# The second layer's loop: the same stages in another sequence on every engine

## The chip, the cores and the metric

The kernel runs on one core of one Trainium2 chip. The metric is the device time of one execution in microseconds (us).

## What is computed

A decoder of two layers over 64 batches of 128 tokens, 256 channels each, in float32. Each layer is a self-mixing block, a cross-attention to a context and a feed-forward block, each behind a normalisation and added to the running row `x`. The change touches only the second layer up to its gate:

```python
x = x + _L1_attn_ref(_layernorm(x), ...)              # rms norm, q k v, 16 heads on 4 k/v heads, s + s @ w_o
x = x + _L1_xattn_ref(_layernorm(x), ctx_1024, ...)   # one head of 256, keys and values from the context
x = x + _L1_ffn_ref(_layernorm(x), ...)               # 8 experts, the best 2 of each token, and a shared one
```

## The kernel before

The rows of `x` stay on the chip for all 64 batches (`x_res`). The phase "layer1" runs one batch per step through some 50 stages. There is no scheduler: each engine executes its own instruction list in the order in which its function `step(i)` is written, and waits on semaphores that other engines raise. `pipeline(eng, lag, step)` writes out the first `lag + 1` steps, makes a hardware loop of the steps up to 63, and writes out the last `lag`. A stage that is written with `b = i - k` works on batch `i - k` in step `i`, so that a step mixes several batches.

The stages of one batch `b`, by their prefix:

- `s_`, the self-attention: `s_head` and `s_tanh` (the end of the layer before), `s_join` (adds to `x` and takes the row's statistics), a reciprocal root on GpSimd (`inverse_root`), `normed("s")`, `s_transpose`, copies into a high and a low part (`s_hi`, `lo`), `s_project` (q, k, v), `s_rotary`, `s_values`, `s_turn_qk`, `s_heads`. Then the 16 heads in four groups of four: `scores` (two groups at a time, 0 and 1), `maximum`, `exponents`, `turn` (transposes the exponents), `take` or `take_by_vector` (copies them back), `values`, and the inverse sums: `inverse`, `turn_inverse`, `take_inverse`, `normalise`. At the end the output projection: `s_ohi`, `lo("s_o")`, `s_out`, `s_residual` (with the next statistics).
- `d_`, the cross-attention: `normed("d")`, `d_transpose`, `d_project`, `d_heads`, `d_scores`, `d_maximum`, `d_exp`, `d_turn`, `d_values`, `d_residual` (with the gate's statistics); GpSimd adds a bias (`add_bias`).
- `g_`, the gate: `g_norm`, `g_transpose`, `g_logits`.

A statistics stage is four VectorE instructions in a row, of which the last (line 309) lets GpSimd raise the variance to the power -0.5 (line 291); `normed` waits for that result. Beside the batches, a strip of the experts' weights is loaded per step, copied by ScalarE (`weights_high`) and subtracted by GpSimd (`weights_low`). SyncE's queue issues three loads per step, also in written order.

Where buffers are single, a stage waits for the reader before it: `d_project` of a batch writes the bank that `d_residual` of the batch before reads, `scores` of groups 2 and 3 writes the banks that `exponents` of groups 0 and 1 read, and `s_values` overwrites what `values` reads.

In the last steps VectorE also takes the first pieces of the choice of experts (`early_choice`, four pieces, one after each of its last steps).

Of the kernel before, what the change touches and what calls it, by code (L numbers as in the profile page):

```python
# [26 lines left out]
P = 128  # L27
D = 256
# [19 lines left out]
ds = bass.ds  # L48
# [76 lines left out]
def decoder(nc, args, xo_dram, cum_dram, table, out):  # L125
# [4 lines left out]
    with ExitStack() as stack:  # L130
# [1409 lines left out]
        with phase("layer1") as block:  # L1540
            @block.sync
            def _(e):
                e.dma_start(dbv_row, dbv).then_inc(S["l1_bias"], 16)

                def load_output(b):
                    if past(b): e.wait_ge(S["s_u"], b)
                    e.dma_start(s_xo_, tile(xo_dram, b)).then_inc(S["s_xo"], 16)

                def load_weights(b):
                    if past(b): e.wait_ge(S["w2_lo"], b)  # L1550
                    e.dma_start(w_piece, experts_in[b] if isinstance(b, int) else experts_in[ds(b, 1)].rearrange("o p n -> p (o n)"))\
                        .then_inc(S["w2_load"], 16)

                def load_context(b):
                    if past(b): e.wait_ge(S["d_vmm"], b)
                    e.dma_start(d_ctx_, tile(ctx, b)).then_inc(S["d_ctx"], 16)

                def step(i):
                    b = i
                    if live(b):  # L1560
                        load_output(b)
                    b = i - 3
                    if live(b):
                        load_context(b)
                    b = i - 2
                    if live(b):
                        load_weights(b)

                pipeline(e, 3, step)
                e.wait_ge(S["s_proj"], NB)  # L1570
                e.dma_start(t_table, table[:, C_END:R_END]).then_inc(S["t_table"], 16)

            @block.tensor
            def _(e):
# [72 lines left out]
                def step(i):  # L1647
                    b = i - 2
                    if live(b):
                        att1["scores"](e, b, 1)  # L1650
                    b = i - 1
                    if live(b):
                        s_transpose(b)
                    b = i - 3
                    if live(b):
                        s_out(b)
                    b = i - 2
                    if live(b):
                        att1["turn"](e, b, 1)
                    b = i - 1  # L1660
                    if live(b):
                        s_project(b)
                    b = i - 2
                    if live(b):
                        att1["turn"](e, b, 2)
# [4 lines left out]
                    if live(b):  # L1670
                        att1["turn"](e, b, 3)
                    b = i - 4
                    if live(b):
                        d_scores(b)
                    b = i - 2
                    if live(b):
                        att1["values"](e, b)
                    b = i - 6
                    if live(b):
                        g_logits(b)  # L1680
                    b = i - 1
                    if live(b):
                        s_turn_qk(b)
                    b = i - 4
                    if live(b):
                        d_turn(b)
                    b = i - 2
                    if live(b):
                        att1["turn_inverse"](e, b)
                    b = i - 3  # L1690
                    if live(b):
                        d_transpose(b)
                    b = i - 1
                    if live(b):
                        att1["scores"](e, b, 0)
                    b = i - 4
                    if live(b):
                        d_values(b)
                    b = i - 3
                    if live(b):  # L1700
                        d_project(b)
                    b = i - 1
                    if live(b):
                        att1["turn"](e, b, 0)
# [4 lines left out]
            def _(e):  # L1709
# [40 lines left out]
                def step(i):  # L1750
                    b = i - 5
                    if live(b):
                        d_exp(b)
                    b = i - 2
                    if live(b):
                        s_heads(b)
                    b = i - 5
                    if live(b):
                        copy("d_ptr", b + 1, d_PT, bank[6][:, 0:P], "d_pt", ("d_pv", b))
                    b = i - 3  # L1760
                    if live(b):
                        att1["take_inverse"](e, b)
                    b = i - 4
                    if live(b):
                        copy("d_tr", b + 1, d_T, blocks(5, 2), "d_xcT", ("d_qk", b))
                    b = i - 3
                    if live(b):
                        copy("s_o", b + 1, s_oT[:, 0], s_o_.rearrange("p (k t) -> p k t", k=2), "s_ohi", ("s_proj", b))
                    b = i - 2
                    if live(b):  # L1770
                        att1["exponents"](e, b, 0)
                        att1["exponents"](e, b, 1)
                    b = i - 4
# [3 lines left out]
                    if live(b):  # L1777
                        att1["take"](e, b, 0)
                    b = i - 4
                    if live(b):  # L1780
                        copy("d_vmm", b + 1, d_v_, bank[6][:, 0:D], "d_v", ("d_pv", b))
                    b = i - 1
                    if live(b):
                        copy("s_tr", b + 1, s_T[:, 0], blocks(0, 2), "s_hi", ("s_qkv", b))
                    b = i - 2
                    if live(b):
                        att1["exponents"](e, b, 2)
                        att1["exponents"](e, b, 3)
                        att1["take"](e, b, 2)
# [4 lines left out]
                    if live(b):  # L1794
                        weights_high(b)
# [3 lines left out]
                    b = i  # L1799
                    if live(b):  # L1800
                        s_tanh(b)
# [16 lines left out]
            def _(e):  # L1818
# [83 lines left out]
                def step(i):  # L1902
                    b = i - 2
                    if live(b):
                        normed("s", b, s_xn_, x_res[:, ds(b * D, D)], s_cols, "s_tr", b)
                    b = i - 1
                    if live(b):
                        s_head(b)
                    b = i - 4
                    if live(b):  # L1910
                        lo("s_o", b, s_oT[:, 1], s_o_.rearrange("p (k t) -> p k t", k=2), s_oT[:, 0])
                    b = i - 3
                    if live(b):
                        att1["maximum"](e, b, 2)
                        att1["maximum"](e, b, 3)
                    b = i - 2
                    if live(b):
                        lo("s_", b, s_T[:, 1], blocks(0, 2), s_T[:, 0])
                    b = i - 3
                    if live(b):  # L1920
                        att1["take_by_vector"](e, b, 1)
                    b = i - 4
                    if live(b):
                        s_residual(b)
                    b = i - 3
                    if live(b):
                        att1["take_by_vector"](e, b, 3)
                    b = i - 5
                    if live(b):
                        d_maximum(b)  # L1930
# [4 lines left out]
                    if live(b):  # L1935
                        s_rotary(b)
                    b = i - 3
                    if live(b):
                        att1["inverse"](e, b)
                    b = i - 7  # L1940
                    if live(b):
                        g_logits(b)
                    b = i - 4
                    if live(b):
                        normed("d", b, d_xn_, x_res[:, ds(b * D, D)], d_cols, "d_tr", b)
                    b = i - 1
                    if live(b):
                        s_join(b)
# [3 lines left out]
                    b = i - 2  # L1952
                    if live(b):
                        att1["maximum"](e, b, 0)
                        att1["maximum"](e, b, 1)
                    b = i - 5
                    if live(b):
                        d_residual(b)

# [11 lines left out]
                def early_choice(i):  # L1971
                    if i >= NB + 3:
                        next(early)

                pipeline(e, 7, step, tail=early_choice)

            @block.gpsimd
            def _(e):
# [11 lines left out]
                def step(i):  # L1990
                    b = i - 13
                    if live(b):
                        inverse_root(e, "g", b, *g_cols[2:])
                    b = i - 11
                    if live(b):
                        inverse_root(e, "d", b, *d_cols[2:])
                        add_bias(b)
                    b = i - 10
                    if live(b):
                        weights_low(b)  # L2000
                    b = i - 8
# [3 lines left out]
                pipeline(e, 13, step)  # L2005
# [535 lines left out]
```

## Time and profile before

| | |
|---|---|
| median of 3 runs | 3358.44 us (3357.75 to 3362.98) |
| the profiled execution | 3365.25 us |
| its span, first to last instruction | 3363.5 us |
| mean granted TensorE clock | 0.962 of full speed |

The profiled execution lies 6.81 us above the median of the runs. All rows of the trace below are from that execution, and times in them count from the start of its span. Engines in the rows: PE is TensorE (PEld its weight loads), ACT is ScalarE, DVE is VectorE, POOL is GpSimd, SPq is SyncE's queue.

### The profile page before, as it was taken

Reading aid. Unit: us, or ns where it says so; the run is one execution under the profiler, and the core shown is the slowest. Engines: PE = TensorE matmul, PEld = TensorE weight load, DVE = VectorE, ACT = ScalarE, POOL = GpSimd, SP = SyncE. Lnnn points to the kernel's source line nnn. Section 1 sums busy time; section 2 is a strip of 40 time slices with the busy share of each in tenths; the row PEclk is TensorE's granted clock in tenths of the full one; section 3 lists DMA queues with packets and bytes.
Section 4 is the critical chain, followed back from the end, with each engine's and each line's share of the span. In section 5 each row is a group of like instructions: output and inputs, shape, how many; then the busy total and the mean of one; then the engine's idle time right before and its main releaser. Section 6 shows DMA issues by size and latency. Waiting matters only on the chain. (4 is left out here: it accounts for less than half of the span.)

```text
span 3363.5 us, 90349 instructions
## 1 busy us (share of the span) xinstructions
PE 3043.3 (90%) x26647; PEld 2630.4 (78%) x26648; DVE 2622.8 (78%) x7542; ACT 2253.0 (67%) x8327; POOL 747.2 (22%) x1002
## 2 busy tenths in 40 slices
PE   6699999999999999999997788888888888599998
PEld 4588888888888888888886677777777777487998
DVE  5688888888888888888884577777777777787776
ACT  4477777777777777777774677777777777243333
POOL 0122222222222222222221111111111111033333
PEclk8799999999999999999999899999999999699999
DMA  5111111111111111111110000000000000023443
GB/s 202 36 42 42 45 52 41 41 41 42 44 52 41 41 41 42 44 52 41 41 42 14 22 20 23 19 19 22 21 19 23 19 19 19 10 104 117 135 139 88
DMA packets 128164, 161.51 MB, mean 48 GB/s; under 512 B 35027, under 2 KB 92000, under 8 KB 126560
## 3 DMA queue, kind: packets, MB, share of 16 engines
q1 hardware_dynamic: 117456, 126.94, 12.8%
q0 software_dynamic: 10640, 33.71, 2.6%
q8 instruction: 37, 0.61, 0.1%
q14 instruction: 31, 0.25, 0.0%
HBM read 102.60 MB, written 61.53 MB: 49 GB/s over the span
## 5 line engine op out<-in xcount | busy, mean ns | idle before, releaser
L644 ACT ACTIVATE work<-bank,att 128x128 f32<-128x128 f32 x2048 | 720.5, 377 | 75.9 <-DVE att L634 70.0
L644 ACT ACTIVATION_READ_ACCUMULATOR work<-bank,att 128x1 f32 x2048 | 445.6, 218 | 0.0
L291 POOL TENSOR_TENSOR tiny<-tiny,const 128x1 f32<-128x1 f32 x384 | 214.8, 559 | 1001.9 <-DVE tiny L309 991.9
L634 DVE TENSOR_REDUCE att<-bank 128x4 f32<-128x512 f32 x512 | 335.1, 686 | 126.5 <-PE bank L627 126.3
L1149 DVE SCALAR_TENSOR_TENSOR work<-work,small 128x127 f32<-128x127 f32 (+2 forms) x1152 | 317.4, 345 | 75.1 <-ACT work L975 70.6
L627 PEld LDWEIGHTS bank<-work 32*128 32x128 f32 x4096 | 257.0, 191 | 123.8 <-issue 94.0
L663 PE MATMUL bank<-const,work 128*128 128x128 f32 x2048 | 321.4, 280 | 22.6 <-ACT work L644 18.4
L627 PE MATMUL bank<-work 32*128 32x128 f32 x4096 | 306.7, 289 | 37.9 <-ACT work L1733 26.0
L663 PEld LDWEIGHTS bank<-const,work 128*128 128x128 f32 x2048 | 237.5, 142 | 76.1 <-ACT work L644 38.7
L177 PE MATMUL bank<-w1r,workr 128*128 (+2 forms) x802 | 267.7, 334 | 0.3 <-issue 0.2
L177 PE MATMUL bank<-w0r,workr 128*128 128x256 f32 (+1 forms) x640 | 215.7, 337 | 36.2 <-DVE workr L1129 33.3
L197 PE MATMUL bank<-extra,w0p 128*128 128x128 f32 x1536 | 243.7, 282 | 2.7 <-ACT r_tfi_ L1041 1.7
L179 PE MATMUL bank<-w1r,workr 128*128 (+2 forms) x802 | 242.0, 302 | 0.0
L178 PE MATMUL bank<-w1r,workr 128*128 (+2 forms) x802 | 241.9, 302 | 0.0
L197 PE MATMUL bank<-d_state,w0p 128*128 128x128 f32 x1536 | 236.3, 277 | 0.0
L197 PEld LDWEIGHTS bank<-extra,w0p 128*128 128x128 f32 x1536 | 204.5, 194 | 11.1 <-ACT r_tfi_ L1041 2.1
L197 PEld LDWEIGHTS bank<-d_state,w0p 128*128 128x128 f32 x1536 | 204.6, 194 | 0.0
L179 PE MATMUL bank<-w0r,workr 128*128 128x256 f32 (+1 forms) x640 | 196.9, 308 | 0.0
L178 PE MATMUL bank<-w0r,workr 128*128 128x256 f32 (+1 forms) x640 | 196.7, 307 | 0.0
L197 PE MATMUL bank<-work,w0p 128*128 128x128 f32 x1536 | 184.9, 278 | 0.5 <-ACT work L961 0.5
L197 PEld LDWEIGHTS bank<-work,w0p 128*128 128x128 f32 x1536 | 179.5, 195 | 0.9 <-ACT work L961 0.9
L1391 POOL TENSOR_TENSOR x_res<-x_res,rows 128x256 f32 (+1 forms) x64 | 46.6, 727 | 596.0 <-DVE work L1132 596.0
(321 smaller groups left out, 8086.0 us busy)
## 6 DMA issues: line engine op xcount, KB each, us to landing
work<-decay_sums SPq DMA_DIRECT2D x128, 256.0 KB, 3.3
work<-pair_rows SPq DMA_DIRECT2D x91, 258.0 KB, 2.7
pair_rows<-extra SPq DMA_DIRECT2D x128, 182.0 KB
work<-in_ctx SPq DMA_DIRECT2D x128, 128.0 KB, 2.0
x_res<-in_x POOLq DMA_DIRECT2D x8, 1024.0 KB, 14.1
recurrence_out<-r_xo_ SPq DMA_DIRECT2D x64, 128.0 KB, 1.7
work<-recurrence_out SPq DMA_DIRECT2D x64, 128.0 KB, 2.0
work<-in_experts SPq DMA_DIRECT2D x64, 60.0 KB, 1.9
```

The source lines that it names most:

```text
L177: pe.matmul(out_, lhs[0], rhs[0], start=first, stop=False)
L178: pe.matmul(out_, lhs[0], rhs[1], start=False, stop=False)
L179: return pe.matmul(out_, lhs[1], rhs[0], start=False, stop=last)
L197: last = pe.matmul(out_, w[:, k, n0:n0 + P], act[:, k, :], start=first and k == 0, stop=last_ and k == 1)
L291: e.tensor_tensor(y_, x_, const[:, C_ROOT:C_ROOT + 1], ALU.pow).then_inc(S[pre + "_rs"], 1)
L627: mm = e.matmul(sc_banks[g % 2][:, c:c + P], qT[32 * g:32 * g + 32, odd, blk, :], kT[32 * g:32 * g + 32, blk, :], start=True, stop=True)
L634: e.tensor_reduce(a_nm[:, 4 * g:4 * g + 4], sc_banks[g % 2][:, :].rearrange("p (h k) -> p h k", k=P), AX.X, ALU.max, negate=True).then_inc ...
L644: last = e.activation(Pb[g % 2][:, c * P:c * P + P], sc_banks[g % 2][:, c * P:c * P + P], ACT.Exp, bias=a_nm[:, 4 * g + c:4 * g + c + 1], ...
L663: last = e.transpose(pt_banks[g % len(pt_banks)][:, h * P:h * P + P], Pb[g % 2][:, h * P:h * P + P], ident)
L1149: last = e.scalar_tensor_tensor(out=m_acc[:, j, k:P], in0=m_raw_[:, j, 0:P - k], scalar=cw[:, j, CONV - 1 - k:CONV - k], in1=m_acc[:, j, k:P],
L1391: e.tensor_tensor(x_res[:, ds(b * D, D)], x_res[:, ds(b * D, D)], bo2_row, ALU.add).then_inc(S["c_x1b"], 1)
```

## The change

The instructions stay the same; their order within the loop of the second layer changes on all engines. On TensorE and ScalarE the largest moves are `s_transpose` (to just behind `scores` 0), `s_hi` (to just behind `exponents` 1), `s_ohi` (from ahead of `exponents` 0 to behind it), `d_exp` (from behind `s_tanh` to ahead of it) and `d_v` (from ahead of `exponents` 2 to behind `exponents` 3). VectorE and GpSimd have other lags. The diff, with TensorE, ScalarE and SyncE shortened:

```diff
@@ sync
+                    if live(b):
+                        load_weights(b)
+                    b = i - 4
                     if live(b):
                         load_context(b)
-                    b = i - 2
-                    if live(b):
-                        load_weights(b)
-
-                pipeline(e, 3, step)
+
+                pipeline(e, 4, step)
...
@@ scalar
-                    b = i - 5
-                    if live(b):
-                        d_exp(b)
...
+                    b = i - 4
+                    if live(b):
+                        d_exp(b)
+                    b = i
+                    if live(b):
+                        s_tanh(b)
                     b = i - 1
                     if live(b):
                         s_values(b)
...
@@ vector
-                    b = i - 2
-                    if live(b):
+                    b = i - 3
+                    if live(b):
+                        att1["inverse"](e, b)
+                    b = i - 1
+                    if live(b):
+                        s_join(b)
                         normed("s", b, s_xn_, x_res[:, ds(b * D, D)], s_cols, "s_tr", b)
-                    b = i - 1
+                    b = i - 6
+                    if live(b):
+                        g_norm(b)
+                    b = i - 2
+                    if live(b):
+                        att1["maximum"](e, b, 0)
+                        att1["maximum"](e, b, 1)
+                    b = i - 3
+                    if live(b):
+                        att1["normalise"](e, b, s_o_)
+                    b = i - 5
+                    if live(b):
+                        d_residual(b)
+                    b = i
                     if live(b):
                         s_head(b)
...
+                    b = i - 3
+                    if live(b):
+                        s_residual(b)
+                    b = i - 1
+                    if live(b):
+                        s_rotary(b)
+                    b = i - 2
+                    if live(b):
+                        att1["take_by_vector"](e, b, 3)
                     b = i - 4
...
                         d_maximum(b)
+                    b = i - 3
+                    if live(b):
+                        normed("d", b, d_xn_, x_res[:, ds(b * D, D)], d_cols, "d_tr", b)
...
                         g_logits(b)
...
-                    if i >= NB + 3:
+                    if i >= NB + 2:
                         next(early)
 
-                pipeline(e, 7, step, tail=early_choice)
+                pipeline(e, 6, step, tail=early_choice)
...
@@ gpsimd
-                    b = i - 13
+                    b = i - 5
                     if live(b):
                         inverse_root(e, "g", b, *g_cols[2:])
-                    b = i - 11
+                    b = i - 2
+                    if live(b):
+                        weights_low(b)
+                    b = i - 3
                     if live(b):
                         inverse_root(e, "d", b, *d_cols[2:])
+                    b = i - 4
+                    if live(b):
                         add_bias(b)
-                    b = i - 10
-                    if live(b):
-                        weights_low(b)
-                    b = i - 8
+                    b = i
                     if live(b):
                         inverse_root(e, "s", b, *s_cols[2:])
 
-                pipeline(e, 13, step)
+                pipeline(e, 5, step)
```

VectorE, loop body, before the change, from `normed("d")` (line 1844) to the first maximum (line 634); line 1837 is `s_join`, 303 to 309 its statistics, 706 `normalise`:

```order
L1844 TENSOR_SCALAR work<-x_res,tiny 128x256
L1837 ISA
L1837 TENSOR_TENSOR x_res<-work,x_res 128x256
L303 BN_STATS tiny<-x_res 128x6
L306 BN_AGGR tiny<-tiny 128x2
L309 TENSOR_SCALAR tiny<-tiny 128x1
L706 TENSOR_TENSOR work<-bank1,work 128x256
L633 ISA
L634 TENSOR_REDUCE att<-bank2 128x4
```

After the change, from the last of `s_join`'s statistics to that maximum; lines below the changed places are six lower, so that 1838 is `normed` and 1883 and 1884 the gate's two columns:

```order
L309 TENSOR_SCALAR tiny<-tiny 128x1
L1838 TENSOR_SCALAR work<-x_res,tiny 128x256
L1882 REGISTER_ALU
L1883 ISA
L1883 TENSOR_SCALAR tab<-tiny 128x1
L1884 ISA
L1884 TENSOR_SCALAR tab<-tiny 128x1
L1838 ISA
L1838 TENSOR_SCALAR work<-x_res,tiny 128x256
L633 ISA
L634 TENSOR_REDUCE att<-bank2 128x4
```

`normed` of the self-attention stood behind the loop's start and now directly follows the statistics that it needs; `g_norm` stands between it and the maximum, and `normalise` has gone behind the maximum.

VectorE, the end of the loop body, before the change; 1883 is `d_residual`:

```order
L1883 SCALAR_TENSOR_TENSOR x_res<-bank6,tiny,x_res 128x256
L303 BN_STATS tiny<-x_res 128x6
L306 BN_AGGR tiny<-tiny 128x2
L309 TENSOR_SCALAR tiny<-tiny 128x1
L168 REGISTER_ALU
L168 COMPARE_AND_BRANCH
```

After the change; 1865 and 1868 are `d_maximum`, 1838 is `normed("d")`, 1889 the gate's logits:

```order
L1865 TENSOR_REDUCE tiny<-bank6 128x1
L1868 TENSOR_SCALAR tiny<-tiny 128x1
L1838 TENSOR_SCALAR work<-x_res,tiny 128x256
L1889 ISA
L1889 TENSOR_TENSOR tab<-bank5,small 128x8
L168 REGISTER_ALU
L168 COMPARE_AND_BRANCH
```

The loop now closes behind the gate's logits, with `inverse` as the first stage of the next step, where it closed behind `d_residual`'s statistics.

ScalarE, loop body, before the change, from `take` of group 2 (line 670) to `s_tanh` (line 1720); 1713 copies the gate's transposes, 1806 is `weights_high`, 1725 `s_values`:

```order
L670 ACTIVATE work<-bank4 128x512
L1712 REGISTER_ALU
L1713 ACTIVATE work<-bank5 128x256
L1805 REGISTER_ALU
L1806 ISA
L1806 ACTIVATE w1r<-work 128x120
L1723 ISA
L1725 ACTIVATE work<-bank0 128x4x16
L1719 REGISTER_ALU
L1720 ACTIVATE work<-work 128x256
```

After the change, from the gate's copy; 1741 is `d_exp`, 1714 `s_tanh`, 1719 `s_values`, and the last row copies `d_turn`'s result:

```order
L1707 ACTIVATE work<-bank5 128x256
L670 ACTIVATE work<-bank4 128x512
L1741 ACTIVATE work,tiny<-bank6,tiny 128x128
L1713 REGISTER_ALU
L1714 ACTIVATE work<-work 128x256
L1717 ISA
L1719 ACTIVATE work<-bank0 128x4x16
L1707 ACTIVATE work<-bank6 128x128
```

`d_exp` and `s_tanh` stand ahead of `s_values`; before, `s_tanh` stood behind it and `d_exp` first in the next step, and `weights_high` ahead of `take` of group 2.

## Rows read from the trace of the kernel before

**Rows 1.** Busy time by engine in stretches: start and end, length, busy time and instructions of each engine, granted clock.
```profile
1951.22:2818.96 867.74, 772.74 (x7370) 656.04 (x7370) 644.73 (x1981) 655.85 (x2916) 153.04 (x275) 0.96 0.07 21
2314.75:2330.04 15.29, 13.56 (x134) 11.48 (x134) 11.72 (x37) 11.84 (x54) 2.77 (x5) 1.00 0.07 21
```

**Rows 2.** One line's summary: the copy of the values, line 1725, all batches.
```profile
L1725 ACT ACTIVATE work<-bank x64: 223/223/224, 1858.1 to 2848.7; 128x64 f32<-128x64 f32 x64
```

**Rows 3.** Timeline, VectorE, one step: start, duration, engine, line, operation, tiles, count, [idle before, releaser].
```profile
2327.55 0.69 DVE L675 COPY work<-bank 128x512 f32<-128x512 f32 x1 [0.83 <-PE bank L663]
...
2328.63 0.15 DVE L1889 TENSOR_SCALAR tab<-tiny 128x1 f32 x1
...
2329.33 0.42 DVE L1851 TENSOR_TENSOR work<-bank,const 128x256 f32<-128x256 f32 x1
...
2329.92 0.24 DVE L651 RECIPROCAL att<-att 128x16 f32<-128x16 f32 x1
...
2330.41 0.16 DVE L1895 TENSOR_TENSOR tab<-bank,small 128x8 f32 x1
...
2330.48 0.40 DVE L1844 TENSOR_SCALAR work<-x_res,tiny 128x256 f32 x1
...
2330.80 0.42 DVE L1837 TENSOR_TENSOR x_res<-work,x_res 128x256 f32 x1
...
2332.06 0.15 DVE L309 TENSOR_SCALAR tiny<-tiny 128x1 f32<-128x1 f32 x1
...
2333.47 1.29 DVE L634 TENSOR_REDUCE att<-bank 128x4 f32<-128x512 f32 x2 [0.47 <-PE bank L627]
```

**Rows 4.** Timeline, ScalarE and TensorE, the same step.
```profile
2326.66 0.64 ACT L670 ACTIVATE work<-bank 128x512 f32<-128x512 f32 x1
...
2330.04 0.22 ACT L1725 ACTIVATE work<-bank 128x64 f32<-128x64 f32 x1 [2.28 <-DVE work L1857]
...
2330.41 0.52 PE L1592 MATMUL bank<-const,work 128*128 128x128 f32 x3 [0.44 <-ACT work L1725]
...
2331.04 0.28 ACT L1731 ACTIVATE work<-bank 128x128 f32<-128x128 f32 x1
...
2332.29 1.16 PE L627 MATMUL bank<-work 32*128 32x128 f32 x16 [0.43 <-ACT work L1733]
...
2334.33 0.37 ACT L644 ACTIVATE work<-bank,att 128x128 f32<-128x128 f32 x1 [0.88 <-DVE att L634]
```

**Rows 5.** Timeline, ahead of that stretch: from the first exponents to the third.
```profile
2319.04 0.37 ACT L644 ACTIVATE work<-bank,att 128x128 f32<-128x128 f32 x1 [0.88 <-DVE att L634]
...
2320.32 0.73 PEld L191 LDWEIGHTS bank<-w1p,work 128*128 128x128 f32 x4
...
2321.99 0.97 PEld L627 LDWEIGHTS bank<-work 32*128 32x128 f32 x16 [0.34 <-ACT work L644]
...
2323.91 0.37 ACT L644 ACTIVATE work<-bank,att 128x128 f32<-128x128 f32 x1
```

**Rows 6.** Timeline, VectorE behind GpSimd, in the first steps of the second layer.
```profile
1853.01 0.41 DVE L1844 TENSOR_SCALAR work<-x_res,tiny 128x256 f32<-128x256 f32 x1 [0.73 <-POOL tiny L291]
```

**Rows 7.** Timeline, VectorE, the first instruction of a loop body in the second layer.
```profile
2321.67 0.41 DVE L1844 TENSOR_SCALAR work<-x_res,tiny 128x256 f32 x1 [0.42 <-issue]
```

**Rows 8.** Timeline, VectorE, last and first instruction of the first layer's loop body.
```profile
1222.15 0.42 DVE L1250 SCALAR_TENSOR_TENSOR d_state<-r_tfi_ 128x256 f32<-128x256 f32 x1
1222.59 0.88 DVE L1175 TENSOR_SCALAR work<-work,tiny 128x128 f32<-128x128 f32 x4
```

**Rows 9.** Timeline, the last gate of the second layer: normalising it, its logits.
```profile
2885.70 0.40 DVE L1844 TENSOR_SCALAR work<-x_res,tiny 128x256 f32<-128x256 f32 x1
...
2887.41 1.02 PE L1643 MATMUL bank<-w_gate,work 128*128 128x8 f32 x4 [0.47 <-ACT work L1713]
```

**Rows 10.** Timeline, GpSimd: a strip of weights, then a root.
```profile
2331.77 0.44 POOL L1987 TENSOR_TENSOR w1r<-work,w1r 128x120 f32 x1
...
2332.29 0.55 POOL L291 TENSOR_TENSOR tiny<-tiny,const 128x1 f32<-128x1 f32 x1
```

More of the change, by code:

```diff
@@ L1670, in step @@
                     if live(b):
+                        att1["turn"](e, b, 2)
                         att1["turn"](e, b, 3)
@@ L1778, in step @@
                         att1["take"](e, b, 0)
+                        att1["exponents"](e, b, 2)
+                        att1["exponents"](e, b, 3)
                     b = i - 4
@@ L1781, in step @@
                         copy("d_vmm", b + 1, d_v_, bank[6][:, 0:D], "d_v", ("d_pv", b))
[L1782 to L1784 removed]
                     b = i - 2
                     if live(b):
[L1787 to L1789 removed]
+                        weights_high(b)
                     b = i - 6
@@ L1798, in step @@
                         s_values(b)
-                    b = i
+                    b = i - 4
                     if live(b):
-                        s_tanh(b)
+                        copy("d_ptr", b + 1, d_PT, bank[6][:, 0:P], "d_pt", ("d_pv", b))
+                    b = i - 1
+                    if live(b):
+                        s_heads(b)
+                    b = i - 3
+                    if live(b):
+                        copy("d_tr", b + 1, d_T, blocks(5, 2), "d_xcT", ("d_qk", b))
+                    b = i - 2
+                    if live(b):
+                        att1["take_inverse"](e, b)
                 def weights_high(b):
@@ L1902, in step @@
                 def step(i):
-                    b = i - 2
+                    b = i - 3
                     if live(b):
-                        normed("s", b, s_xn_, x_res[:, ds(b * D, D)], s_cols, "s_tr", b)
+                        att1["inverse"](e, b)
                     b = i - 1
                     if live(b):
[L1908 to L1930, printed above, removed]
+                        s_join(b)
+                        normed("s", b, s_xn_, x_res[:, ds(b * D, D)], s_cols, "s_tr", b)
                     b = i - 6
@@ L1958, in step @@
                         d_residual(b)
+                    b = i
+                    if live(b):
+                        s_head(b)
+                    b = i - 3
+                    if live(b):
+                        lo("s_o", b, s_oT[:, 1], s_o_.rearrange("p (k t) -> p k t", k=2), s_oT[:, 0])
+                    b = i - 2
+                    if live(b):
+                        att1["maximum"](e, b, 2)
+                        att1["maximum"](e, b, 3)
+                    b = i - 1
+                    if live(b):
+                        lo("s_", b, s_T[:, 1], blocks(0, 2), s_T[:, 0])
+                    b = i - 2
+                    if live(b):
+                        att1["take_by_vector"](e, b, 1)
+                    b = i - 3
+                    if live(b):
+                        s_residual(b)
+                    b = i - 1
+                    if live(b):
+                        s_rotary(b)
+                    b = i - 2
+                    if live(b):
+                        att1["take_by_vector"](e, b, 3)
+                    b = i - 4
+                    if live(b):
+                        d_maximum(b)
+                    b = i - 3
+                    if live(b):
+                        normed("d", b, d_xn_, x_res[:, ds(b * D, D)], d_cols, "d_tr", b)
+                    b = i - 6
+                    if live(b):
+                        g_logits(b)
                 links = 0
```

67 lines of the change are left out of this document (17 added, 50 removed).

## The prediction

> **What bounds the kernel now.** I read the busy time of stretches first. In a step at full clock TensorE is busy 13.56 of 15.29 us, VectorE 11.72 and ScalarE 11.84 [rows 1]: none is full, so the step is set by a ring of waits that closes from batch to batch, and not by the work of one engine. The second view is one line's summary: the copy of the values runs once per batch, 64 times, from 1858.1 to 2848.7 us [rows 2]; that stretch is what the change can touch, beside the ends. In the loop, 55 steps fill 867.74 us at a granted clock of 0.96 [rows 1]. At 15.29 us each they would take 841.0, so 26.7 us go to steps in which the clock was lowered.
>
> The third view is the timeline, from which I put the ring together. It has five pieces, each from the start of one stage to the start of the next:
>
> 1. From the last copy out of the transposes (`take_by_vector` 3, 2327.55) to the first maximum (2333.47): 5.92 us [rows 3].
> 2. From there to the first exponents (2334.33): 0.86 us [rows 3, 4].
> 3. From `exponents` 0 (2319.04) to `exponents` 2 (2323.91): 4.87 us [rows 5].
> 4. `exponents` 2 and 3, until ScalarE takes the next stage (2326.66): 2.75 us [rows 4, 5].
> 5. From there, over the last transposes on TensorE, to `take_by_vector` 3: 0.89 us [rows 3, 4].
>
> They add up to 15.29, the whole step, so this is the ring. In piece 1 the reader is to see the hand-overs: VectorE goes through `d_maximum`, `g_norm` and `s_rotary`; ScalarE has sat idle for 2.28 us when `s_values` starts at 2330.04; TensorE turns q and k; ScalarE does `s_tanh` and `d_exp` first and starts `s_heads` only at 2331.04; `scores` 0 starts at 2332.29 [rows 4], and VectorE idles 0.47 us for it [rows 3].
>
> **The change part by part.** No instruction is added or removed, so the cost lies in where they wait.
>
> Piece 1 loses the detour of `s_rotary` (it now stands ahead of `take_by_vector` 3) and of `d_exp` and `s_tanh` (they fill the 2.28 us idle). Two routes lead to the first maximum now, and the later one counts.
>
> The route over ScalarE and TensorE: `d_maximum` 1.08 (2327.55 to 2328.63 [rows 3]); `d_exp`, `s_tanh` and `s_values` at most 1.00 (2330.04 to 2331.04, the same three in another order [rows 4]); from `s_values` to the turning of q and k 0.37, and that 0.52; `s_heads` to `scores` 0 1.25 (2331.04 to 2332.29); `scores` 0 to the maximum 1.18 [rows 3, 4]. Together 5.40 us.
>
> The route on VectorE alone is new: all of `d_maximum`, `normed("d")`, logits, loop end, `inverse`, `s_join`, `normed("s")` and `g_norm` now stand ahead of the maximum. By start-to-start distances: `d_maximum` 1.08; a normalisation 0.32 (2330.48 to 2330.80); `inverse` 0.49 (2329.92 to 2330.41); `s_join` with its statistics 1.26 (2330.80 to 2332.06); `g_norm` 0.70 (2328.63 to 2329.33) [rows 3]. Then two pieces that the loop of before does not have in these places. `normed("s")` follows its own statistics, so that VectorE stands while GpSimd takes the root: the first steps show this pair with 0.73 us idle [rows 6], behind the 0.15 of the last statistic [rows 3]; I take 0.88 together, and as upper bound 0.15 more, since the hand-over to the first exponents inside the loop shows 0.88 idle [rows 4] where this pair shows 0.73. The loop's end falls between the logits and `inverse`: 0.44 from start to start where a layer's loop closes behind a longer instruction [rows 8], 0.57 where it closes behind one of 0.15 with 0.42 idle [rows 7], and 0.07 if the longer instruction ahead hides it (the distance behind the logits, 2330.41 to 2330.48 [rows 3]). I take 0.44, since a normalisation stands right ahead. The sum is 1.08 + 0.32 + 0.44 + 0.49 + 1.26 + 0.88 + 0.32 + 0.70 = 5.49 us, at most 5.77. Below 5.40 it can't count, because the other route is as long.
>
> The Trainium skill (Perfetto Trace Analysis, GPSIMD Engine Instruction) holds GpSimd's reported spans for unreliable and would time it by its neighbours. The row above does so: by the root's own span of 0.55 [rows 10] the stop would be 0.18 shorter and the sum 5.31, under the other route.
>
> Pieces 2, 4 and 5 keep their stages and their order: 0.86, 2.75, 0.89. In piece 3 the copy of `d_v` leaves and `s_ohi` comes, one copy for another: 0 to 0.15. TensorE's side of it could bind: `normalise` now runs ahead of `d_residual`, which is 0.32 later, and `d_project`'s last part, which started at 2320.32, waits for it. From 2320.32 to `scores` 1 at 2321.99 are 1.67 us, of which 0.34 was idle for the exponents [rows 5]: the 0.32 fits into it, to 0.02. I take 0.08 for piece 3.
>
> The new step is 5.49 + 0.86 + 4.95 + 2.75 + 0.89 = 14.94 us, 0.35 less. For 55 steps that is 19.3 us. The steps written out ahead of and behind the loop I leave as they are; the loads of context and weights move in SyncE's queue but are each issued most of a step ahead of their use, and cost nothing; without that cover each would add its landing to a step.
>
> At the end something is lost. The gate's last logits come 2.73 us after its normalisation (2885.70 to the end of the matmul, 2887.41 and 1.02 [rows 9]). Before, a piece of the early choice stood between them on VectorE; now `g_norm` and `g_logits` are in one step with nothing between, and that piece has gone to a place where nothing waits. I add 2.7 us.
>
> Sum: 3365.25 - 19.3 + 2.7 = 3348.6 for an execution like the profiled one, which is 6.81 above the median of the runs; on the median's scale 3358.44 - 16.6 = 3342 us. With 5.40 and nothing in piece 3 the step is 14.77 and the time 3332; with 5.77 and 0.15 it is 15.29 and the time 3361.
>
> **The rivals.**
>
> *VectorE waits for the other root and the kernel gets slower.* GpSimd now takes the strip of weights ahead of the root that `normed("d")` needs, and the strip waits for two copies on ScalarE behind the last exponents. By rows that is 0.28 to 0.64 per copy [rows 4], 0.52 from the strip to the root [rows 10] and the 0.73 stop [rows 6]: 1.81 to 2.53 us behind `exponents` 3, while VectorE is there at 0.89 + 1.08 = 1.97. So it is from on time to 0.56 late. It decides for slower from 0.35 late; at 0.56 the step is 15.50 and the time 3358.4 + 55 x 0.21 + 2.7 = 3373. For it speaks that VectorE's route is now the longer one and has no slack; against it, that both copies are small.
>
> *The gain goes elsewhere.* If `scores` 1 misses its 0.02 us of slack in piece 3 by 0.3, because TensorE's loop end now stands right ahead of `turn` 0, the step is 15.24 and the time 3358.4 - 2.8 + 2.7 = 3358, no change. For it speaks the missing slack, against it that TensorE showed no idle of its own at the loop's end in that place [rows 5].
>
> *The clock.* 26.7 us of the loop are lost to the lowered clock. If the new pattern of short stops lowers it twice as often, the time is 3342 + 27 = 3369; if it no longer does, 3342 - 27 = 3315. The whole loop stood at 0.96 with TensorE busy 772.74 of 867.74 us, and the step at 1.00 was as busy, 13.56 of 15.29 [rows 1], so the rows favour neither. The Trainium skill (TensorE: Matmul & The Clock Gate, A second HAM failure mode) warns that frequent short stops between groups of matmuls make the clock swing between its levels; that the clock swings here the 0.96 bears out, and a sequence that splits the stops further would by that rule go to the 3369.
>
> **How the numbers follow.** The forecast (3332 to 3351) gets 0.53, no gain 0.20, the slower root 0.12, the clock worse 0.08, the clock better 0.07. About 0.2%, 6.7 us, is what a measurement of this kernel can tell from no change. Faster is the forecast and the better clock, 0.60; within is the second rival, 0.20; slower the two others, 0.20. The range goes from 3318 to 3371: it leaves out most of the better clock and the upper half of the slower cases.
>
> **What would show it.** The distance between two copies of the values falls from 15.29 to about 14.9 at full clock. VectorE stops some 0.7 us ahead of `normed("s")`, released by GpSimd, and no longer waits for TensorE ahead of the first maximum. ScalarE's 2.28 us ahead of `s_values` are gone. The prediction is wrong if VectorE waits for GpSimd ahead of `normed("d")`, if TensorE's weight loads wait ahead of `scores` 1 for anything but the exponents, or if the loop's mean clock leaves 0.96.

## The result, and the profile after

The changed kernel takes 3324.98 us in the median of 4 runs (3323.83 to 3326.74), the kernel before 3358.97 in the same session (3357.75 to 3362.98): a ratio of 0.9896, with a 95% interval of 0.9881 to 0.9911, or 34 us less. The forecast was 16 us less; the measured time lies in the range, nearer to the rival of the better clock (3315) than to the forecast. The profiled execution took 3325.3 us, with a span of 3323.5, so that here, unlike before, it lies at the median.

First the same stretch as in [rows 1], TensorE and the others from the seventh to the 62nd copy of the values, again 55 steps.

```profile
1951.80:2775.30 823.50, 738.89 (x7371) 626.06 (x7370) 663.41 (x1982) 655.35 (x2917) 164.06 (x275) 1.00 0.08 22
```

The granted clock is 1.00 where it was 0.96, and 55 steps take 823.5 us, 14.97 each: every step is at full clock. Three steps of the kernel before show what a lowered clock was there, each from one copy of the values to the next (length, busy time of TensorE, granted clock):

```profile
2452.39:2470.73 18.34, 16.70 (x134) 0.81 0.06 18
2470.73:2486.03 15.30, 13.53 (x134) 1.00 0.07 21
2486.03:2502.73 16.70, 15.05 (x134) 0.90 0.06 19
```

0.81 and 0.90 are means: in the trace the clock stands at 0.5 of full speed (1.2 of 2.4 GHz) for part of such a step and at 1.00 for the rest. Such a part is called a fall here. The loop before held 13 falls, 61.4 us in all. After the change there is none.

Second, one step after the change, for the ring (lines as in the order shown above; 1719 is `s_values`, 1725 and 1727 `s_heads`, 1877 `d_residual`, 1889 the gate's logits):

```profile
2300.48 0.37 ACT L644 ACTIVATE work<-bank,att 128x128 f32<-128x128 f32 x1 [1.74 <-DVE att L634]
...
2302.09 0.73 PEld L191 LDWEIGHTS bank<-w1p,work 128*128 128x128 f32 x4 [0.53 <-DVE x_res L1877]
...
2303.58 0.97 PEld L627 LDWEIGHTS bank<-work 32*128 32x128 f32 x16 [0.17 <-ACT work L644]
...
2305.50 0.37 ACT L644 ACTIVATE work<-bank,att 128x128 f32<-128x128 f32 x1
...
2308.26 0.42 ACT L1707 ACTIVATE work<-bank 128x256 f32<-128x256 f32 x1
...
2309.15 0.69 DVE L675 COPY work<-bank 128x512 f32<-128x512 f32 x1 [0.22 <-PE bank L663]
...
2310.07 0.73 POOL L1975 TENSOR_TENSOR x_res<-x_res,rows 128x256 f32 x1
...
2310.16 0.79 DVE L1838 TENSOR_SCALAR work<-x_res,tiny 128x256 f32 x1
...
2310.87 0.15 DVE L1889 TENSOR_TENSOR tab<-bank,small 128x8 f32 x1
2310.94 0.23 DVE L651 RECIPROCAL att<-att 128x16 f32<-128x16 f32 x1
...
2311.14 0.22 ACT L1719 ACTIVATE work<-bank 128x64 f32<-128x64 f32 x1
...
2311.51 0.52 PE L1592 MATMUL bank<-const,work 128*128 128x128 f32 x3 [0.23 <-ACT work L1719]
...
2312.15 0.28 ACT L1725 ACTIVATE work<-bank 128x128 f32<-128x128 f32 x1 [0.55 <-PE bank L1592]
...
2313.40 1.16 PE L627 MATMUL bank<-work 32*128 32x128 f32 x16 [0.49 <-ACT work L1727]
...
2313.50 0.41 DVE L1838 TENSOR_SCALAR work<-x_res,tiny 128x256 f32 x1 [0.67 <-POOL tiny L291]
...
2314.10 0.41 DVE L1838 TENSOR_SCALAR work<-x_res,tiny 128x256 f32 x1
...
2314.58 1.29 DVE L634 TENSOR_REDUCE att<-bank 128x4 f32<-128x512 f32 x2
...
2315.44 0.37 ACT L644 ACTIVATE work<-bank,att 128x128 f32<-128x128 f32 x1 [1.74 <-DVE att L634]
```

Read from the copy of the last transposes (2309.15, the start of piece 1) to the first maximum (2314.58): 5.43 us, where [rows 3] had 5.92. ScalarE's 2.28 us ahead of `s_values` [rows 4] are gone. VectorE stops 0.67 for GpSimd ahead of `normed("s")` (2313.50), as the first steps had shown [rows 6]. The other pieces: to the first exponents 0.86; from those at 2300.48 to `exponents` 2 at 2305.50 5.02; to the next stage 2.76; to the copy 0.89. Sum 14.96, the step to 0.01.

Last, the accounts of the two profiled spans, 3363.5 and 3323.5, cut at the first and last copy of the values. Ahead of the first: 1858.15 before, 1859.73 after, +1.6. Between the two: 990.57 and 945.20, -45.4, of which 55 x 0.33 = 18.0 are the shorter step, 26.7 the clock of before, and 0.7 the first and last steps. Behind the last: 514.8 and 518.6, +3.8. Together -40.0; the medians are 34 apart, since the profiled execution of before lay 6.8 above the median of its first three runs.

### The profile page after: what moved, and what is told of

It is laid out like the page before. It is cut to its first block and busy times, and to the rows that moved or that the text cites. A ratio compares the mean times of both kernels' runs of the same rounds, so it can differ in the third digit from the quotient of the medians.

```text
span 3323.5 us, 90422 instructions
## 1 busy us (share of the span) xinstructions
PE 3013.8 (91%) x26647; PEld 2602.1 (78%) x26648; DVE 2644.4 (80%) x7542; ACT 2254.7 (68%) x8327; POOL 758.4 (23%) x1002
## 5 line engine op out<-in xcount | busy, mean ns | idle before, releaser
L291 POOL TENSOR_TENSOR tiny<-tiny,const 128x1 f32<-128x1 f32 x384 | 227.8, 593 | 839.8 <-DVE tiny L309 834.5
L663 PEld LDWEIGHTS bank<-const,work 128*128 128x128 f32 x2048 | 233.4, 142 | 81.2 <-ACT work L644 37.5
```

The costliest lines, as they stand in the source:

```text
L291: e.tensor_tensor(y_, x_, const[:, C_ROOT:C_ROOT + 1], ALU.pow).then_inc(S[pre + "_rs"], 1)
L663: last = e.transpose(pt_banks[g % len(pt_banks)][:, h * P:h * P + P], Pb[g % 2][:, h * P:h * P + P], ident)
```

## The experiments

Two questions: what set the clock, and what sets the step. The first three kernels ask whether the clock fell because of the order (theory A) or because of the length and the idle time of a step (theory B).

**The kernel after, made as long as before.** One copy more on ScalarE:

```diff
                         att1["exponents"](e, b, 2)
+                        e.activation(r_xo_[:, 0:256], const[:, 0:256], ACT.Copy)
                         att1["exponents"](e, b, 3)
```

> The changed kernel with one more ScalarE copy (256 columns, its result unused) between the third and fourth group of exponents, a place that is on the ring whatever else binds. Every theory: the step grows by the copy's 0.28 to 0.35 us, from 14.97 to 15.25 to 15.32, about the length of before, and 57 steps of it add 16 to 20 us. Theory A, the clock's falls go with TensorE's order: none comes back, all steps alike, 3325 + 18 = 3343 us. Theory B, the falls go with the length of the step or with the time that TensorE stands still in it, whatever the order: they come back with some 20 to 27 us more, 3343 + 23 = 3366 us.

Measured: 3344.18 us, ratio 0.9945 [0.9928, 0.9961]. Loop:

```profile
1954.92:2794.29 839.37, 738.13 (x7371) 1.00 0.08 21
```

The step is 15.26 us, as long as before, TensorE is busy for less of it (738.13 of 839.37 us, before 772.74 of 867.74 [rows 1]), and the clock stays at 1.00. So neither a step as long as before nor more idle time in it is enough to lower the clock.

**The same copy in the kernel before.**

> The kernel before with the same additional ScalarE copy. Every theory: the step grows from 15.29 to 15.57 to 15.64, 16 to 20 us in all. Theory A (order): the falls stay, as frequent as before, 3359 + 18 = 3377 us. Theory B1 (time that TensorE stands still): more falls than before, over 3377 us. Theory B2 (the length alone, by the way the step slides against something of a fixed period): the falls change their distance, or go: 3350 to 3400 us.

Measured: 3439.08 us, ratio 1.0229 [1.0212, 1.0246].

```profile
1953.22:2889.13 935.91, 825.64 (x7370) 0.90 0.07 19
```

The clock falls in 52 of the 55 steps, and 51 steps are 17.06 to 17.07 long; two steps without a fall take 15.65 and 15.66. The time lies in B1's range (over 3377), but B1's cause, more standing still, brought no fall in the kernel after. So the falls belong to the order of before, and a copy on ScalarE changes how often they strike, by far more than theory A had priced. Why is not shown; the length alone is not it, as a kernel below with a step of 15.61 has none.

**Stops of TensorE filled, first places.** In the kernel before, one matmul on constants ahead of `s_project` and two ahead of `values`:

```diff
+                        fill_gate(b)
                         s_project(b)
...
+                        fill_values(b)
                         att1["values"](e, b)
```

> The kernel before with three more TensorE matmuls on constants (128x128, 0.25 us each, results unused) in two of its stops: one ahead of the projection of q, k, v (a stop of 0.42 us), two ahead of the values (a stop of 0.55 us). They should fit into the stops, so the step stays at 15.29 to 15.35 at full clock in every theory. Theory B1 (time that TensorE stands still): its stops fall from some 1.7 to 1.0 us a step, the clock's falls go, 3359 - 22 = 3337 us. Theory A or B2 (order of the useful work, or the length): the falls stay, 3359 us, or up to 3 us more.

Measured: 3362.43 us, ratio 0.9996 [0.9986, 1.0006], a step of 15.31, 10 falls and 44.4 us at the lower clock. One of its steps at full clock:

```profile
2313.20:2328.51 15.31, 14.12 (x140) 1.00 0.07 21
```

Filling these two stops did not cure it, although TensorE is now busy for 14.12 us of a step, 13.56 before [rows 1].

I then looked at where the falls of before begin: all of them 2.3 to 3.3 us behind the copy of the values, which is just behind the start of `scores` 0 (2.25 behind the copy in [rows 4]). One of them, behind the copy at 2452.39: the stretch up to 2.40 behind it and the stretch from there on (length, busy time of TensorE, granted clock), and `scores` 0 of that step.

```profile
2452.39:2454.79 2.40, 1.44 (x10) 1.00 0.00 0
2454.79:2457.79 3.00, 3.00 (x20) 0.50 0.00 0
```

```profile
2454.64 1.97 PE L627 MATMUL bank<-work 32*128 32x128 f32 x16 [0.43 <-ACT work L1733]
```

Ahead of it, from the end of the gate's logits on, TensorE stops 0.44 for the turning of q and k and 0.43 for `scores` 0 [rows 4]. In the changed kernel the stops there are 0.23 and 0.49, and `d_values` now works between them. The next theory A is therefore narrower: it is this one stretch. Three kernels test it from both sides.

**This stretch filled, in the kernel before.** Constants ahead of the gate's logits, and three times the same transposes:

```diff
                     e.wait_ge(S["g_xnT"], b + 1)
+                    for _ in range(4):
+                        e.matmul(bank[5][:, 0:P], upper, ident, start=True, stop=True)
...
-                        att1["turn_inverse"](e, b)
+                        att1["turn_inverse"](e, b, 3)
```

> The kernel before, with extra TensorE work between the values and scores 0 of a step: four matmuls on constants ahead of the gate's logits (about 0.44 us at 0.109 us each) and the transposes of the inverse sums three times instead of once (0.44 us more). Both lie in stops that the kernel before has there (2329.9 to 2330.41 and 2331.7 to 2332.29), so the step at full clock should stay 15.29 to 15.45. Theory A (the clock falls because TensorE works too little in this one stretch of the order, around the start of scores 0, where every fall of the kernel before begins 2.3 to 3.3 us behind a values copy): the falls vanish, and the time is 3358 - 27 = 3331 (3328 to 3342 with a longer step). Theory B (some other part of the order, or the number of stops of a step): the falls stay as in the earlier fill of other stops (10 to 13 falls), 3355 to 3365.

Measured: 3358.07 us, ratio 0.9988 [0.9978, 0.9997]. No fall is left, but the step grew to 15.61, since the gate's logits came later and VectorE waited 0.53 us for them. The time alone lies in theory B's range (3355 to 3365), but the trace shows theory A's outcome: the gain by the clock paid for the longer step.

**Only the transposes three times** (the second half of that diff).

> The kernel before with half of the extra TensorE work: only the transposes of the inverse sums are done three times instead of once (0.44 us more), in a stop of 0.6 us ahead of scores 0; the four matmuls ahead of the gate's logits, which held VectorE up by 0.53 us and made the step 15.61 us, are left out. The step at full clock stays 15.29. Theory A (TensorE works too little between the values and scores 0): falls vanish or get rare (0 to 4), 3331 to 3341. Theory B (they vanished in the fuller version because the step changed to 15.61): the falls stay, 10 to 13 of them, 3355 to 3363.

Measured: 3339.47 us, ratio 0.9931 [0.9915, 0.9948]. Loop, then TensorE from the values to `scores` 0:

```profile
1951.29:2793.39 842.10, 769.24 (x7590) 1.00 0.07 21
```

```profile
2317.06 1.08 PE L698 MATMUL bank<-work 128*32 128x128 f32 x32 [0.38 <-issue]
...
2319.12 0.52 PE L1592 MATMUL bank<-const,work 128*128 128x128 f32 x3 [0.44 <-ACT work L1725]
2319.81 0.33 PE L1626 MATMUL bank<-const,work 128*128 128x128 f32 x1 [0.16 <-ACT work L1747]
2319.97 0.82 PE L681 MATMUL bank<-const,att 128*128 128x128 f32 x6
```

The step is 15.31, the ring of before untouched; all that is new are four needless transposes in the stop ahead of `scores` 0. The clock holds 1.00 and 23 us are gained by work that computes nothing. The run with two other stops filled, above, has the same step and more work added (TensorE busy for 14.12 us of it, here 13.98), and 10 falls: at one length of the step, the place of the added work decided and not its amount. One step of the kernel here:

```profile
2303.45:2318.76 15.31, 13.98 (x138) 1.00 0.08 21
```

**This stretch emptied, in the kernel after:** `d_values` back behind `scores` 0, as before.

```diff
-                        d_values(b)
                         att1["scores"](e, b, 0)
+                        d_values(b)
```

> The kernel after with one move: the values of the cross-attention (two matmuls, about 0.43 us) go back behind scores 0, where the kernel before had them. VectorE and ScalarE are unchanged. The step at full clock: 14.97, or up to 15.06 if the project behind scores 0 gives the delay on to scores 1 (0.43 against a stop of 0.34). Theory A (the stretch between values and scores 0 decides on the clock): it is emptied by 0.43 us, falls come back, some 10 or more in the loop, 3340 to 3357. Theory B (something else of the order): no falls, 3325 to 3330.

Measured: 3340.57 us, ratio 0.9935 [0.9918, 0.9951].

```profile
1951.63:2790.65 839.02, 749.42 (x7371) 0.98 0.08 21
```

```profile
2318.52 0.52 PE L1592 MATMUL bank<-const,work 128*128 128x128 f32 x3 [0.23 <-ACT work L1719]
...
2320.40 1.16 PE L627 MATMUL bank<-work 32*128 32x128 f32 x16 [0.93 <-ACT work L1727]
```

The step at full clock stays 14.95, but the stop ahead of `scores` 0 is 0.93 instead of 0.49, and 11 falls are back, 37.5 us at the lower clock. One stage's place decides, from both sides; theory A holds. Why only 11 or 13 of 55 steps fall, when the steps between them show the same order, stays open.

The other six kernels ask about the ring, all from the kernel after; none has a fall in the loop.

**`normalise` behind `d_residual` on VectorE.**

```diff
-                        att1["normalise"](e, b, s_o_)
                         d_residual(b)
+                        att1["normalise"](e, b, s_o_)
```

> The changed kernel with the normalisation of the heads put behind the residual of the cross-attention on VectorE, as it stood relative to it before. Theory of the ring: piece 3 (first to third exponents, 5.02 us in the changed kernel, 4.87 before) is bound by TensorE's wait for that residual ahead of the second scores; it comes 0.32 us earlier, piece 3 falls to 4.87 to 4.92 and the step to 14.82 to 14.87, 6 to 9 us in all, 3317 us. Rival, the extra 0.15 us of piece 3 come from ScalarE's own list (one copy for another): the step stays at 14.97, 3325 us, or grows if the later normalisation makes the copy behind it wait. No clock falls expected in either.

Measured: 3315.62 us, ratio 0.9862 [0.9846, 0.9879], a step of 14.815. TensorE's wait for `d_residual`:

```profile
2296.76 0.73 PEld L191 LDWEIGHTS bank<-w1p,work 128*128 128x128 f32 x4 [0.20 <-DVE x_res L1877]
```

It fell from 0.53 to 0.20, and piece 3 from 5.02 to 4.87 as expected: piece 3 is set by that wait. This kernel is the fastest of all here, 11 us under the changed one by the two ratios (0.0034 of 3359), of which the step explains 0.15 x 55 = 8.

**The gate's normalisation behind the first two maxima** (`g_norm` moved below `maximum` 0 and 1), alone and with the move above.

> The kernel after with the gate's normalisation behind the first two maxima on VectorE instead of ahead of them. VectorE's route to the first maximum gets 0.70 shorter. If the route over ScalarE and TensorE binds the first maximum (as read from the trace: scores 0 end 1.18 after their start, VectorE is there 0.15 earlier), the step goes from 14.97 to 14.92 at the least, by other hand-overs 15.0 at the most: 3322 to 3328. If VectorE's route binds, the step falls by 0.3 or more: 3308 or less. No falls by either.

> The kernel after with both moves on VectorE: normalise behind d_residual (which alone gave a step of 14.815 and 3315.6 us) and the gate's normalisation behind the first two maxima. If the two routes to the first maximum are level there (VectorE reaches it at 2309.35, scores 0 end at 2309.40 in the trace of the single move), the step gets at most 0.05 shorter: 3312 to 3316. If VectorE alone bound it: 0.3 to 0.7 shorter, 3277 to 3299. The other theory, that d_residual's wait for the values of the cross-attention now binds: no change, 3316.

Measured: alone 3350.86 us, ratio 0.9965 [0.9953, 0.9976], step 15.40; with `normalise` moved 3330.19, ratio 0.991 [0.9893, 0.9926], step 15.07. Both expectations missed, since I had not counted who stands behind `g_norm` in its new place. Of the single move:

```profile
2326.12 1.29 DVE L634 TENSOR_REDUCE att<-bank 128x4 f32<-128x512 f32 x2 [0.66 <-PE bank L627]
...
2329.04 0.73 PEld L191 LDWEIGHTS bank<-w1p,work 128*128 128x128 f32 x4 [0.97 <-DVE x_res L1877]
```

`d_residual` is late by `g_norm`, and TensorE's wait for it goes from 0.53 to 0.97: piece 3 again. The question itself is answered by the first row: VectorE, freed of `g_norm`, idles 0.66 for `scores` 0, and the maximum comes 5.42 behind the copy, where it came 5.43 without the move. ScalarE and TensorE set piece 1.

**The gate one batch earlier on all engines,** with `normalise` moved, so that `g_norm` stands where VectorE idles; and, beside it, the gate's logits behind the values on TensorE and `s_tanh` ahead of `d_exp`.

```diff
-                    b = i - 6
+                    b = i - 5
                     if live(b):
                         g_norm(b)
```

> The kernel after with normalise behind d_residual (step 14.815, 3315.6 us) and the gate one batch earlier on all engines, so that its normalisation stands behind s_head, where VectorE has 0.58 + 0.21 us idle ahead of the third maximum. It takes 0.70 from VectorE's route to the first maximum and nothing from d_residual. If ScalarE and TensorE bind the first maximum (VectorE idles 0.66 there in the run with the gate behind the maxima, and the piece was no shorter than 5.42), the step is 14.77 to 14.82 and the time 3312 to 3316; if VectorE's route binds, 0.3 or more is gained, 3299 or less. One risk: if GpSimd's root for the gate is late at its new place, the third maximum is late, and the step 15.0 or more.

> As the run with the gate one batch earlier, and besides TensorE takes the gate's logits behind the values and d_turn instead of ahead of them (values then start when take_by_vector 3 ends, 0.15 to 0.2 earlier), and ScalarE takes s_tanh ahead of d_exp. If the route take_by_vector 3, values, s_values, turn of q and k, s_heads, scores 0 sets the first maximum, the step gets 0.1 to 0.2 shorter than in the run beside it: 14.6 to 14.7, 3304 to 3310. If VectorE's route binds, no change against that run. The other way it could go: the gate's logits now hold VectorE up ahead of the inverse sums, about 0.33, which must stay under the idle time it has at the first maximum, 0.66.

Measured: 3321.92 us, ratio 0.988 [0.9863, 0.9896], step 14.90; and 3350.95, ratio 0.9966 [0.9953, 0.9978], step 15.38. In the first, VectorE idles 0.76 at the first maximum and nothing is gained, so its route did not bind; `s_heads` starts 0.1 later behind the turning of q and k than without the move, and why stays open. Both expectations missed. In the second the danger that was named came, and the logits cost more than the idle time was worth:

```profile
2306.02 0.17 DVE L1889 TENSOR_TENSOR tab<-bank,small 128x8 f32 x1 [0.83 <-PE bank L1643]
...
2306.50 0.25 DVE L651 RECIPROCAL att<-att 128x16 f32<-128x16 f32 x1 [0.31 <-issue]
```

VectorE waits 0.83, and then the loop's end costs another 0.31.

**The bias earlier on GpSimd,** with `normalise` moved: `add_bias` ahead of `weights_low`.

> The kernel after with normalise behind d_residual (step 14.815, 3315.6 us) and one move on GpSimd: the bias of the cross-attention is added ahead of the strip of weights instead of behind the root for the cross-attention. There it ran beside VectorE's normalisation for the cross-attention (add at 2304.92 for 0.73, normalisation at 2305.01), which took 0.78 where others of the same shape take 0.41. Theory 1 (the two slow each other down): the normalisation takes 0.41 again and VectorE's route to the first maximum is 0.37 shorter; since scores 0 bind there (start 2308.25 and 1.18 to the maximum at 2309.43), the step stays 14.77 to 14.815, 3313 to 3316. Theory 2 (the longer time is a wait of another kind in the normalisation): it stays 0.78. If VectorE's route bound the first maximum in that kernel, the step would fall by 0.3 and the time to 3299.

Measured: 3319.47 us, ratio 0.9878 [0.9861, 0.9894], step 14.83. The time lies above the expected 3313 to 3316, but by the intervals it can't be told from the kernel without this move (0.9862 [0.9846, 0.9879]).

```profile
2308.22 0.41 DVE L1838 TENSOR_SCALAR work<-x_res,tiny 128x256 f32 x1
2308.54 0.16 DVE L1889 TENSOR_TENSOR tab<-bank,small 128x8 f32 x1
...
2308.84 0.25 DVE L651 RECIPROCAL att<-att 128x16 f32<-128x16 f32 x1
...
2312.64 1.29 DVE L634 TENSOR_REDUCE att<-bank 128x4 f32<-128x512 f32 x2 [0.21 <-PE bank L627]
```

Theory 1 holds: away from the add, the normalisation takes 0.41 instead of 0.78. VectorE is at the first maximum 0.21 early and waits for `scores` 0; the step stays.

## Why the prediction was right and wrong

**The step: right in size, in part by luck.** 14.94 forecast, 14.97 measured, with the stops where they were foretold. Pieces 2, 4 and 5 came at 0.86, 2.76 and 0.89 against 0.86, 2.75 and 0.89. Piece 3 came out at 5.02 against 4.95: the 0.02 us of slack that I gave TensorE behind `d_residual` was not enough, and the run with `normalise` moved shows that this wait sets the piece.

**Piece 1: near the sum, by the other route.** 5.43 against a forecast of 5.49, for which VectorE's route was taken as the longer one. The route over ScalarE and TensorE, put at 5.40, is the one that binds (the runs with VectorE freed). VectorE's own was 0.22 too long: `g_norm`'s last instruction starts at 2314.10, and 0.32 behind it (the distance behind a normalisation in [rows 3]) VectorE could go on, 5.27 behind the copy. That 5.49 and 5.43 are so near is luck. On VectorE, `normed("d")` was put at 0.32 and takes 0.71 from start to start (2310.16 to 2310.87), since GpSimd's add runs beside it; the loop's end was put at 0.44 and takes 0.07 (2310.87 to 2310.94), which is the prediction's own case of a long instruction ahead that hides it. These two misses nearly cancel; the rest of the 0.22 is spread over `d_maximum`, the stop for GpSimd and `g_norm`, each 0.06 to 0.10 shorter than forecast. The run with the bias moved shows both in their other state, 0.32 and 0.30.

**The first two rivals did not come, the first narrowly.** GpSimd's root for `normed("d")` is on time, by 0.06 us as its record has it: it ends at about 2310.10, VectorE comes at 2310.16. The second came in small: piece 3 grew by 0.15 over the 4.87 of before, the upper end of what was forecast for it, and not by the rival's 0.3 more.

**The ends: a little more than forecast.** +2.7 was forecast for the drain and +3.8 came. It is there in every trace: behind the last copy of the values the five kernels with the order of before take 512.8 to 515.0 us, the nine with the order of after 517.8 to 520.4. Its terms I have not tested. The 1.6 at the start means nothing: the first copy comes at 1858.2 to 1860.7 in the five and at 1857.5 to 1861.4 in the nine.

**The clock: the step that failed.** The prediction left the loss of 26.7 us as it was, because "the rows favour neither" side, and gave the better clock 0.07. In the profiled executions that whole loss is gone, and it is larger than the ring's 18.0; the loop's mean clock left 0.96, one of the signs that the prediction had named. What failed is that I judged the clock by the busy time of a whole step, 13.56 of 15.29 us, as in [rows 1]. The trace of before had the place: every fall began behind two stops between the values and `scores` 0, and the diff moved `d_values` into that stretch and shortened the stop for `s_values` there from 0.44 to 0.23. Some 0.4 us of work put there switches the falls off (four transposes, step unchanged), and as much taken from there switches them on (one stage, step unchanged). In the medians the clock is worth somewhat less than in the profiled execution: 24 us by the run with the transposes (23.4, and 0.02 x 55 = 1.1 for the longer step).

The Trainium skill (TensorE: Matmul & The Clock Gate, A second HAM failure mode) blames frequent short stops between groups of matmuls. The runs agree that stops of a few tenths of a microsecond do it; yet filling two of them elsewhere left the falls, and one lengthened elsewhere (0.97 for the weight loads of `d_project`'s last part) brought none. What decided here was where they lie, which the prediction didn't look at.

## What to carry to other kernels

When the granted clock of a loop is below 1, list where in the step each fall begins and look at what TensorE does just ahead of it; a change that moves work into or out of that place has to be priced there, not by the step's busy share. A cheap test is to repeat some idempotent TensorE work in that stop. And when a stage is moved, count what then stands behind it: two of the experiments lost 20 us and more against their neighbours because a wait was moved on to a stage that the ring needed.

## What the runs showed of the hardware

- The lowered clock can come back in nearly every step: one copy more on ScalarE in each step of before turned 13 falls into 52, with 51 steps of 17.06 to 17.07 us one like the other.
- VectorE's normalisation of 256 columns takes 0.41 us alone and 0.78 beside GpSimd's add of the same shape. The Trainium skill (SBUF — State Buffer, Who interferes with whom) has VectorE and GpSimd share a pair of ports that one instruction holds to its end; a tensor_scalar is among the instructions it names. The rows agree that the two hinder each other, not that one waits to the end: the add is recorded until 2310.80, so a normalisation that waited for its end would end at 2311.21; it ended at 2310.95. Why is open.
- At the end of VectorE's loop the distance from the gate's logits to `inverse` is 0.07 us where the normalisation ahead of the logits takes 0.79, 0.30 where it takes 0.41 (the run with the bias moved), and 0.48 where the logits had waited for TensorE (2306.02 to 2306.50).
